# A reordered second half in a transformer layer with 8 experts: both first tiles from one weight set, the router interleaved with the output projection, and conversions with 16 KB descriptors

### What is the reference?

```python
def proj(W, bias):
    y = jnp.einsum('bsd,ed->bse', x, W) + bias
    return y.reshape(b, s, H, HD).transpose(0, 2, 1, 3)
...
attn = jax.nn.softmax(jnp.einsum('bhqd,bhkd->bhqk', q, k) * scale, axis=-1)   # q, k rotated
out = jnp.einsum('bhqk,bhkd->bhqd', attn, v)
return jnp.einsum('bsd,ed->bse', out, Wo) + bo
...
routing_weights = jax.nn.sigmoid(x @ Wg.T)             # 8 experts
_, top_k_index = jax.lax.top_k(routing_weights + bias, 2)
top_k_weights = top_k_weights / top_k_weights.sum(axis=-1, keepdims=True)
h1 = jnp.einsum('th,efh->tef', x, W1)                  # FFN = 1024
h3 = jnp.einsum('th,efh->tef', x, W3)
g = jax.nn.silu(h1) * h3 * expert_w[:, :, None]
out = jnp.einsum('tef,ehf->th', g, W2)
...
x = _layernorm(x + attention(x));  x = _layernorm(x + experts(x))
```

### What does the change do?

The slots use the sets in another order: slots 0 and 1 both take set a, slot 2 set b, and from there they alternate (`SEQ_SET`); the index arithmetic on DVE and its constants follow, with 7 more steps. The first loads of experts 0 and 7 and the first gathers are issued in another order and at other times. PE runs the transposes of a token tile and its router matmuls one tile apart, between half tiles of the output projection, and ACT alone does the copies between them, but for the second half of the last tile. `ybuf` has three buffers in place of four, some small tiles lie at other addresses, and the rank step on DVE no longer waits for the stores to `y_rows`. A conversion reads the 16 KB of a row with one descriptor in place of two of 8 KB.

```diff
-DS_OH, DS_ONP, DS_END = 15, 43, 58
+DS_OH, DS_ONP, DS_END = 15, 47, 65
 NSEQ = 23
+SEQ_SET = [0, 0] + [(n + 1) % 2 for n in range(2, NSEQ)]
+SEQ_IDX = [SEQ_SET[:n].count(SEQ_SET[n]) for n in range(NSEQ)]
...
-    ybuf = [at(f"ybuf{i}", kb * K, D, F32) for i, kb in enumerate((168, 176, 152, 160))]
+    ybuf = [at(f"ybuf{i}", (160 + 8 * i) * K, D, F32) for i in range(3)]
...
-    onp = at("onp", 160 * K, 16 * 128, BF16)
-    rhd = at("rhd", 164 * K, 16 * 5 * NSEQ, BF16)
-    jcm = at("jcm", 164 * K, 64 * 7, F32)
+    onp = at("onp", 56 * K, 16 * 128, BF16)
+    rhd = at("rhd", 60 * K, 16 * 5 * NSEQ, BF16)
+    jcm = at("jcm", 60 * K, 64 * 7, F32)
...
-    def pe_router(t, tt):
+    def pe_xT(t, tt):
 
         t.wait_ge(sem.dve_x1, tt + 1)
         if tt == 0:
             t.wait_ge(sem.act_ao, 2 * NH)
             t.wait_ge(sem.gld, 48)
         else:
-            t.wait_ge(sem.act_xT, tt)
-            t.wait_ge(sem.dve_xT, tt)
+            t.wait_ge(sem.act_xT, 2 * tt)
         for dc in range(NDC):
             ins = t.transpose(tbank(6 + dc // 8)[:, (dc % 8) * 128:(dc % 8) * 128 + 128],
                               A(x1b[tt % 2], dc * 128, 128), id_bf.ap())
             if dc % 8 == 7:
                 ins.then_inc(sem.pe_xT, 1)
+
+    def pe_router(t, tt):
         for dc in range(NDC):
-            if dc == 0:
-                t.wait_ge(sem.act_xT, tt + 1)
-            elif dc == 8:
-                t.wait_ge(sem.dve_xT, tt + 1)
+            if dc % 8 == 0:
+                if tt == 7 and dc == 8:
+                    t.wait_ge(sem.dve_xT, 1)
+                else:
+                    t.wait_ge(sem.act_xT, 2 * tt + dc // 8 + 1)
             ins = pe_mm(t, bank(4)[:, tt * 8:tt * 8 + 8], A(x1T, dc * 128, 128),
                         A(wg_sb, dc * NE, NE), tt == 0 and dc == 0, dc == NDC - 1)
         ins.then_inc(sem.pe_lg, 1)
...
-        for u in range(16):
-            pe_oproj(t, u)
-            if u % 2 == 1 and u > 1:
-                pe_router(t, u // 2 - 1)
+        for tt in range(8):
+            pe_oproj(t, 2 * tt)
+            if tt >= 2:
+                pe_router(t, tt - 2)
+            pe_oproj(t, 2 * tt + 1)
+            if tt >= 1:
+                pe_xT(t, tt - 1)
+        pe_router(t, 6)
+        pe_xT(t, 7)
         pe_router(t, 7)
         pe_dispatch(t)
...
-    def dve_x1T(v, tt):
-        v.wait_ge(sem.pe_xT, 2 * tt + 2)
-        if tt > 0:
-            v.wait_ge(sem.pe_lg, tt)
+    def dve_x1T(v):
+        v.wait_ge(sem.pe_xT, 16)
+        v.wait_ge(sem.pe_lg, 7)
         v.tensor_copy(A(x1T, 1024, 1024), tbank(7)).then_inc(sem.dve_xT, 1)
...
         v.wait_ge(sem.pe_rank, 1)
-        v.wait_ge(sem.yst, 16 * 4)
-        v.wait_ge(sem.yso, 16 * 5)
         v.tensor_copy(rk_.ap(), bank(5)[:, 0:72]).then_inc(sem.dve_step, 1)
...
-        v.tensor_scalar(u2_.ap(), A(en_, 7, 1), 2.0, -1.0, ALU.mult,
-                        ALU.add).then_inc(sem.dve_step, 1)
+        v.tensor_scalar(u2_.ap(), A(en_, 7, 1), 2.0, None, ALU.mult).then_inc(sem.dve_step, 1)
+        v.wait_ge(sem.dve_step, 33)
+        v.tensor_scalar(fr_.ap(), sq_.ap(), -1.0, 0.0, ALU.add,
+                        ALU.max).then_inc(sem.dve_step, 1)
         v.wait_ge(sem.dve_step, 34)
         v.tensor_scalar(od_.ap(), sq_.ap(), -2.0, u2_.ap(), ALU.mult,
                         ALU.add).then_inc(sem.dve_step, 1)
         v.wait_ge(sem.dve_step, 35)
-        v.scalar_tensor_tensor(sq_.ap(), sq_.ap(), 2.0, od_.ap(), ALU.mult,
-                               ALU.min).then_inc(sem.dve_step, 1)
+        v.tensor_tensor(fr_.ap(), fr_.ap(), sq_.ap(), ALU.add).then_inc(sem.dve_step, 1)
+        v.wait_ge(sem.dve_step, 37)
+        v.tensor_tensor(fr_.ap(), fr_.ap(), od_.ap(), ALU.min).then_inc(sem.dve_step, 1)
+        v.tensor_scalar(u2_.ap(), A(en_, 7, 1), 99.0, 15.0 - 16 * 99.0, ALU.mult,
+                        ALU.add).then_inc(sem.dve_step, 1)
+        v.wait_ge(sem.dve_step, 39)
+        v.scalar_tensor_tensor(sq_.ap(), fr_.ap(), u2_.ap(), fr_.ap(), ALU.is_ge,
+                               ALU.add).then_inc(sem.dve_step, 1)
...
-        v.tensor_tensor(ne_.ap(), ex, A(dcst, C_EXP, NSEQ),
+        v.tensor_scalar(u2_.ap(), A(en_, 7, 1), 17.0, None, ALU.max).then_inc(sem.dve_step, 1)
+        v.wait_ge(sem.dve_step, 50)
+        v.tensor_tensor(ne_.ap()[:, 0:3:2], A(dcst, C_EXP, 5)[:, 2:5:2], A(dcst, C_EXP, 2),
                         ALU.not_equal).then_inc(sem.dve_step, 1)
+        v.tensor_tensor(A(ne_, 1, 1), A(dcst, C_EXP + 3, 1), A(dcst, C_EXP + 2, 1),
+                        ALU.not_equal).then_inc(sem.dve_step, 1)
+        v.tensor_tensor(A(ne_, 3, NSEQ - 3), A(dcst, C_EXP + 5, NSEQ - 3),
+                        A(dcst, C_EXP + 3, NSEQ - 3), ALU.not_equal).then_inc(sem.dve_step, 1)
...
+            if tt > 0:
+                act_x1T(s, tt - 1, 0)
+                act_x1T(s, tt - 1, 1)
...
-            s.wait_ge(sem.pe_xT, 2 * tt + 1)
-            if tt > 0:
-                s.wait_ge(sem.pe_lg, tt)
-            s.copy(A(x1T, 0, 1024), tbank(6)).then_inc(sem.act_xT, 1)
             s.wait_ge(sem.dve_nmr, tt + 1)
-            s.activation(ybuf[tt % 4].ap(), ybuf[tt % 4].ap(), AF.Identity,
+            if tt == 7:
+                act_x1T(s, 7, 0)
+                s.wait_ge(sem.pe_lg, 8)
+                s.activation(sig.ap(), bank(4)[:, 0:64], AF.Exp,
+                             scale=-1.0).then_inc(sem.act_sig, 1)
+            s.activation(ybuf[tt % 3].ap(), ybuf[tt % 3].ap(), AF.Identity,
                          bias=A(m8, 4, 1), scale=A(m8, 3, 1)).then_inc(sem.act_yn, 1)
-        s.wait_ge(sem.pe_lg, 8)
-        s.activation(sig.ap(), bank(4)[:, 0:64], AF.Exp, scale=-1.0).then_inc(sem.act_sig, 1)
...
+    def act_x1T(s, tt, j):
+        s.wait_ge(sem.pe_xT, 2 * tt + j + 1)
+        if tt > 0:
+            s.wait_ge(sem.pe_lg, tt)
+        s.copy(A(x1T, j * 1024, 1024), tbank(6 + j)).then_inc(sem.act_xT, 1)
...
-                    max_dma_last_dim=8192).then_inc(sem.cv, 16)
+                    max_dma_last_dim=16384).then_inc(sem.cv, 16)
...
-        gr = n % 2
+        gr = SEQ_SET[n]
...
-        g.wait_ge(sem.act_ao, 2 * NH)
-        g.memset(A(ohx, 64, 8), 0.0).then_inc(sem.pool_z, 1)
         for c in range(2):
             pool_first(g, 0, c)
         pool_bias(g, 0)
         pool_bias(g, 1)
-        pool_first(g, 0, 2)
+        g.wait_ge(sem.pe_pv, 16 * NH)
+        for c in range(2, 4):
+            pool_first(g, 0, c)
+        g.wait_ge(sem.act_ao, 2 * NH)
+        g.memset(A(ohx, 64, 8), 0.0).then_inc(sem.pool_z, 1)
         for tt in range(2, 8):
             pool_bias(g, tt)
-        g.wait_ge(sem.yst, 16 * 4)
-        pool_first(g, 0, 3)
         g.wait_ge(sem.pe_o, 16)
-        pool_first(g, 1, 0)
-        pool_first(g, 1, 1)
+        for c in range(3):
+            pool_first(g, 1, c)
+        g.wait_ge(sem.cv, 16 * 72)
         g.wait_ge(sem.x1st, 16 * 4)
         g.wait_ge(sem.x1so, 16 * 4)
         g.wait_ge(sem.dve_step, DS_END)
         pool_gather(g, 0, lim_x)
-        g.wait_ge(sem.cv, 16 * 72)
         for c in range(4):
-            g.wait_ge(wls[0][c], 16)
-            pool_weights(g, 0, c, lim_w)
-        pool_first(g, 1, 2)
-        pool_first(g, 1, 3)
-        for c in range(4, 6):
-            pool_first(g, 0, c)
+            pool_next(g, 0, c, lim_w)
         g.wait_ge(sem.pe_xgT, 2)
         pool_gather(g, 1, lim_x)
+        g.wait_ge(sem.yst, 16 * 4)
+        g.wait_ge(sem.yso, 16 * 5)
+        pool_first(g, 0, 4)
+        g.wait_ge(sem.pe_h1, 1)
+        for c in range(2):
+            pool_weights(g, 1, c, lim_w)
+        g.wait_ge(sem.pe_xgT, 4)
+        pool_gather(g, 2, lim_x)
+        g.wait_ge(sem.pe_h3, 1)
+        for c in range(2, 4):
+            pool_weights(g, 1, c, lim_w)
+        pool_first(g, 0, 5)
         for c in range(4, 6):
-            pool_first(g, 1, c)
-        for c in range(4):
-            g.wait_ge(wls[1][c], 16)
+            pool_next(g, 0, c, lim_w)
+        pool_first(g, 1, 3)
+        g.wait_ge(sem.pe_xgT, 6)
+        pool_gather(g, 3, lim_x)
+        for c in range(2):
+            pool_next(g, 2, c, lim_w)
+        g.wait_ge(sem.pe_h1, 2)
+        for c in range(2):
+            pool_weights(g, 3, c, lim_w)
+        pool_scatter(g, 0, lim_y)
+        for c in range(2, 4):
+            pool_next(g, 2, c, lim_w)
+        g.wait_ge(sem.pe_w2, 4)
+        for c in range(4, 6):
             pool_weights(g, 1, c, lim_w)
-        for n in range(2):
-            for c in range(4, 6):
-                g.wait_ge(wls[n][c], 16)
-                pool_weights(g, n, c, lim_w)
-        for n in range(NSEQ):
+        pool_first(g, 1, 4)
+        g.wait_ge(sem.pe_h3, 2)
+        for c in range(2, 4):
+            pool_weights(g, 3, c, lim_w)
+        pool_first(g, 1, 5)
+        for n in range(2, NSEQ):
             if n + 2 < NSEQ:
                 g.wait_ge(sem.pe_xgT, 2 * (n + 2))
                 pool_gather(g, n + 2, lim_x)
```

(93 more changed lines are left out.)

### What did one profiled run look like?

How to read it: one execution, slowest core, us unless ns; L and a number is a source line. 1 busy time by engine, 2 the same in 40 slices (tenths; PEclk the granted TensorE clock), 3 DMA queues, 4 the chain that set the end, 5 groups by cost and what they waited for, 6 DMA issues and landing times.

```text
span 1953.3 us, 23996 instructions; the slowest of 8 cores (1908.7 to 1953.3 us)
## 1 busy us (share of the span) xinstructions
PE 1531.4 (78%) x8305; PEld 792.0 (41%) x8305; DVE 783.6 (40%) x1101; ACT 628.7 (32%) x838; POOL 335.5 (17%) x363
## 2 busy tenths in 40 slices
PE   4789999989799897998537773319978969789970
PEld 2445555545455454553113332104433434344430
DVE  0277777756677564777503225001111101101104
ACT  0156566645455454555501111001111111111114
POOL 4010101000000000101120100213322324223310
PEclk8999999999999898999868886659988989899985
DMA  9999999999999999999996326993598996999539
GB/s 121 173 120 116 117 120 113 120 113 123 116 115 120 114 120 115 115 115 111 185 199 159 120 83 133 173 167 65 144 299 248 296 284 159 295 278 239 149 47 362
DMA packets 73316, 310.74 MB, mean 159 GB/s; under 512 B 19568, under 2 KB 19696, under 8 KB 57456
## 3 DMA queue, kind: packets, MB, share of 16 engines
q0 software_dynamic: 66000, 267.03, 81.2%
q1 hardware_dynamic: 7200, 42.18, 5.7%
HBM read 607.03 MB, written 121.63 MB: 373 GB/s over the span
## 4 chain that ended last, share of the span: by engine, by line
PE 62%; DMA 20%; another core or an unknown queue 6%; issue 4%; DVE 4%; ACT 3%; POOL 1%; ACTq 0%; DVEq 0%; POOLq 0%; SPq 0%
PE pb L274 60%; DMA y_rows<-ost,sidx 9%; DMA xg<-x_rows,gidx 6%; DMA xT<-x_t 4%; ACT ex L989 1%; DVE fst L891 1%; DVE acc L626 1%; PE pb L490 1%; ACT ybuf L1040 1%; ACT ost L1076 1%; DMA y_rows<-ybuf 1%; DVE mx L588 1%; PE pb L515 0%; POOL xT L1139 0%
## 5 line engine op out<-in xcount | busy, mean ns | idle before, releaser
L274 PE MATMUL pb<-xT,wqk 128*128 128x512 bf16 x1536 | 397.2, 394 | 91.4 <-DMA wqk<-wqk_t 52.8
L989 ACT ACTIVATE ex<-pb,mq 128x1024 bf16<-128x1024 f32 x256 | 284.9, 1116 | 294.2 <-PE pb L274 287.7
L626 DVE TENSOR_TENSOR acc<-acc,ex 128x1024 f32<-128x1024 f32 x224 | 273.8, 1222 | 111.3 <-ACT ex L989 108.1
L274 PEld LDWEIGHTS pb<-xT,wqk 128*128 128x128 bf16 x1536 | 153.1, 101 | 282.7 <-issue 119.8
L274 PE MATMUL pb<-wv,xT 128*128 128x256 bf16 x2048 | 257.5, 276 | 1.5 <-ACT vbuf L957 1.3
L274 PEld LDWEIGHTS pb<-wv,xT 128*128 128x128 bf16 x2048 | 201.6, 99 | 59.9 <-issue 6.0
L1076 ACT ACTIVATE ost<-pb,gate 128x512 f32<-128x512 f32 x92 | 62.5, 688 | 361.7 <-PE pb L274 204.6
L274 PE MATMUL pb<-xT,aoT 128*128 128x512 bf16 x512 | 138.6, 439 | 43.1 <-DMA xT<-wo_t 42.8
L274 PE MATMUL pb<-w_b,xgT 128*128 128x512 bf16 x704 | 157.0, 381 | 19.4 <-DMA w_b<-we_bf,widx 19.4
L274 PE MATMUL pb<-w_a,xgT 128*128 128x512 bf16 x768 | 170.3, 380 | 0.2 <-DVE xgT L874 0.2
L274 PE MATMUL pb<-ex,vbuf 128*128 128x512 bf16 x512 | 153.7, 382 | 7.6 <-ACT ex L989 7.6
(11 more groups left out here) (148 smaller groups left out, 1398.2 us busy)
## 6 DMA issues: line engine op xcount, KB each, us to landing
we_bf<-we_t POOLq DMA_DIRECT2D x72, 1024.0 KB, 96.5
wqk<-wqk_t POOLq DMA_DIRECT2D x15, 1024.0 KB, 78.6
w_a<-we_t POOLq DMA_DIRECT2D x6, 2048.0 KB, 53.9
w_b<-we_t POOLq DMA_DIRECT2D x6, 2048.0 KB, 40.5
xT<-x_t POOLq DMA_DIRECT2D x32, 256.0 KB, 38.3
xT<-wo_t POOLq DMA_DIRECT2D x8, 1024.0 KB, 85.4
ybuf<-x_rows SPq DMA_DIRECT2D x8, 1024.0 KB, 10.7
y_rows<-ybuf SPq DMA_DIRECT2D x8, 1024.0 KB, 3.9
```

Of the source, the lines that this page charges most:

```text
L274: return t.matmul(o, lhsT, rhs, start=first, stop=last, skip_group_check=True)
L626: v.tensor_tensor(acc.ap(), acc.ap(), ex[i % 4].ap(), ALU.add).then_inc(sem.dve_acc, 1)
L989: s.activation(ex[i % 4].ap(), pb[spair(h, kc)].ap(), AF.Exp, bias=mq[h % 2].ap(), scale=SCALE).then_inc(sem.act_exp, 1)
```

### How long did it take before?

| | us |
|---|---|
| median of 3 runs | 1958.45 (1954.9 to 1963.19) |
| the profiled execution | 1955.3, span 1953.3 |
| spans of the 8 cores | 1908.7 to 1953.3 |
| PE busy | 1531.4 (78%) |
| DVE, ACT, POOL busy | 783.6, 628.7, 335.5 |

### What was predicted before the run?

The prediction took PE's waits from the output projection to the third slot, not matmuls, as the bound where the change acts. Terms of 30, 10 and 53.7 us made about 94: 1958 - 94 + 15 - 5 = 1874 us, range 1835 to 1915.

### Faster or slower?

Faster: a run takes 5.1% less time than it did.

| | before | changed |
|---|---|---|
| median, us | 1956.68 (4 runs) | 1857.56 (4 runs, 1850.62 to 1866.07) |
| ratio | | 0.9494, 95% interval 0.9439 to 0.9549 |
| spans of the cores, us | 1908.7 to 1953.3 | 1819.0 to 1851.6 |
| PE busy | 1531.4 (78%) | 1512.6 (82%) |

A forecast was written before the change was run, and what follows sets the result against it.

The forecast's parts named there:

- Router waits: Router transposes waiting for copies and matmuls of the same tile: run one tile apart, nearly all vanish, about 30 us saved.
- The wait for the stores to y_rows: Rank step on DVE: its 11.8 us wait for these stores goes, 10 us net of added DVE steps.
- 7 extra DVE steps: Small added steps on DVE, claimed to give back about 2 us of the rank step's saving.
- The first slots: Slot 1 no longer needs set b: 34.3 us wait for gathered rows and 19.4 us for set b go, together 53.7 us.
- 19.4 us "on set b": Part of the first slots' credit: wait for set b itself, gone because slot 1 no longer needs it.
- 15 us given back: Taken off in all for the first gather behind more loads, lost spare queue time and later waits for weights.
- The first gather: Its 21.9 us wait now stands behind three expert 7 loads, not one or two; part of the 15 us.
- The later slots: Denser schedule uses up spare queue time, adding weight waits within the 15 us; sets changing at different slots credited 5 us.
- The 43.1 us at 1440 us: Wait where both sets change expert together; may shrink as they now change at different slots, credited 5 us.
- Descriptors: Conversions in the attention: queue full at 118 GB/s, halving descriptors leaves bytes the same, counted as nothing, either sign possible.

### Why the forecast had the right size, and which of its steps missed

The forecast was 84 us of gain (1874 us); 99 us came (1857.56 us, ratio 0.9494, 0.9439 to 0.9549). The main cause of the measured gain is in two parts. PE no longer stops between the output projection and the router: with the router alone put back, the kernel lost 49 us (ratio 0.9752 against 0.9498; the latter is the changed kernel with 8 KB descriptors, measured on the same chip, which stands for it here). And in the first slots fewer DMAs that PE is waiting for stand behind float32 weight loads in POOL's queue: with the old slot order and the old order of issue put back, it lost 39 us (0.9701 against 0.9498). Together they make 88 of the 97 us on that chip.

- **Router waits, 30 us forecast: right, but only half of what this stage gave.** The waits on x1T copies went from 37.6 to 2.1 us on the slowest core, with 2.5 us of a new wait for the normed rows: 33 us. The stage from the output projection to the rank step gave 59 us in the mean of the 8 cores (242.6 to 183.9). Two terms were missing from the sum:
  - *The clock, about 13 us.* Each token tile had waits of up to 4.4 us for a copy, and the output projection's 512 matmuls were busy 138 us before and 126 us after in the mean of the cores, 439 and 408 ns each. The granted clock from the start of the output projection to the rank step was 0.76 of full speed before, 0.83 after and 0.79 with the router alone put back (core 2); so PE spent less time at 1.2 GHz and more at 2.4 GHz. With the router alone put back the matmuls took 437 ns again, so the waits are the cause. The section "What's actually happening" of the Trainium skill's page "TensorE: Matmul & The Clock Gate" says that the clock is set by how busy PE has been recently; these runs agree, with 437 ns against 408.
  - *The loads of wo, 10 us.* PE waited for them 47.8 us before and 37.6 us after (mean of the cores). Part of it is no gain: PE's wait for DVE's last cast of the attention grew from 3.9 to 8.7 us, and the loads of wo, issued before that, came further meanwhile. With the bias additions moved back behind the attention, the wait for the cast fell to 4.0 us, the wait for wo rose to 41.6 us, and the time stayed (ratio 0.9501). So the delay was taken back in the next wait. The other 6 us have an open cause: they stayed with the bias additions put back, and with the router put back alone (38.9 us). In the mean of the cores the loads took 136 us from the first issue to the last landing before and 129 to 133 us in every other kernel.
- **The wait for the stores to y_rows, 10 us forecast: mis-sized, 4 us.** The chain of waits gave 11.80 us to that store, but a chain gives to the releaser all the time back to its own start. DVE was busy with the top-2 steps for most of it. What it really waited stands in the waits of DVE from 1090 to 1330 us of the kernel before:

```profile
DVE rk__111 L769 <- DMA y_rows<-ybuf: 4.2, 1, 4.2
```

  PE's wait behind it went from 16.0 to 12.1 us, and the time from the rank step to gather 0 from 20.2 to 16.7 us. With the 7 extra DVE steps left out it was 16.0 us: they cost 0.7 us, not 2.
- **The first slots, 54 us less 15: right in size (39 us) by luck, wrong in its reason.** The forecast credited the order of the sets: slot 1 does not need set b. With the slots alternating again, but early loads and a new order of issue, 31 of the 38 us that the stretch from gather 0 to gather 4 loses under the old order stayed gained (130.4, 99.1, 92.7 us); the order of the sets is worth some 6 us. Nor is it the place of the gather: with gather 1 behind three float32 loads again the stretch took 102.6 us, as PE's wait moved from the weights to the rows (one of 21.6 us in place of three, 19.0 us together). Nor is it how full the queue was ahead of the slots: in the 100 us up to gather 0 the DMA share of core 2 was 0.45 in the kernel before and 0.70 in the changed one, but 0.68 in the kernel that lost the 39 us.

  What is left shows in the waits of the kernel before. Its 19.4 us "on set b" were read as waiting for the weights of set b, and were not. POOL and PE on core 7:

```profile
1226.07 1.61 POOL L1098 DMA_DIRECT2D w_b<-we_t  x2
...
1242.22 1.08 POOL L1110 DMA_INDIRECT xg<-x_rows,gidx  x1 [13.06 <-PE pb L490]
1243.30 1.55 POOL L1098 DMA_DIRECT2D w_b<-we_t  x2
1245.11 1.05 POOL L1104 DMA_INDIRECT w_b<-we_bf,widx  x1 [0.27 <-issue]
```

```profile
1290.53 1.86 PE L490 MATMUL pb<-id_bf,xg 128*128 128x128 bf16 x16 [34.27 <-DMA xg<-x_rows,gidx]
1311.79 8.52 PE L274 MATMUL pb<-w_b,xgT 128*128 128x512 bf16 x32 [19.40 <-DMA w_b<-we_bf,widx]
```

  The third and fourth piece of set b, issued at 1226 us, landed by 1263.6 us and the rows at 1290.4 us. The fifth and sixth piece, issued at 1243 us and needed only at the end of slot 1, landed at 1301.7 and 1311.5 us. Behind them stood slot 1's own indirect pieces. They move nothing, as the expert stays, but PE counts them before it starts: the first landed at 1311.7 us, 66.5 us after its issue, and PE started. All 8 cores of the kernel before have this wait, 18.4 to 22.2 us. From the kernel with the old order of issue to that with gather 1 behind three loads, core 2's waits fell by 28.5 us: 21.3 us on weights, as no load stands between slot 1's pieces and the gather any more, and 12.2 us on the second rows, as one of four loads runs ahead of gather 0, where it costs the first rows 5.0 us. The stretch fell by 27.8 us in the mean of the cores. This split is read from waits; no run moved the last two pieces of set b alone.
- **15 us given back: the sum fits, the items were not seen.** The first gather was to wait longer behind three loads of expert 7 in place of one or two; in fact three float32 loads are issued just ahead of it in both kernels (before, one of expert 0 and two of expert 7), and PE waited 21.9 us for it before and 18.7 us after. The later slots were to pay for lost idle time of the queue, and also to gain 5 us by fewer expert changes at once: from the issue of the fifth gather to that of the last the cores took 461.2 us before and 460.0 us after, so neither shows. The 43.1 us at 1440 us was again the length of a DMA in the chain; PE's own wait for those rows was 9.0 us.
- **Descriptors, counted as nothing: right.** With 8 KB put back alone the ratio was 0.9498 (0.9477 to 0.9518) against 0.9494. The stretch from 200 to 400 us moved 23.6 MB at 118 GB/s with 5396 packets and with 3217. The Trainium skill's page "DMA: Bandwidth & Descriptors", section "Where 436 GB/s comes from", gives about 358 GB/s as the HBM limit of a core. An estimate by it: the 118 GB/s are the written side (4.4 KB a packet where a descriptor reads 8 KB); what is written was read at twice the size, 236 GB/s, and most of it was written to HBM again, which makes up to 354 GB/s. That would explain the indifference, but no run here varied the HBM traffic, so the reason stays open.

Summed over the mean of the cores, 59 us of the output projection and router, 4 of the dispatch, 39 of the first slots and nothing of the later ones, less the 7 us by which the attention ends later, make the 95 us of the mean span. Against the forecast of 84 us, the router's stage gave 29 us more (23 of them the clock and the loads of wo, which had no term), the store wait was taken 6 us too large, the 5 us of the later slots did not come, and the 7 us in the attention had no term. That the total came out near the forecast is in part luck: the misses have both signs.

### What carries over to other kernels?

Where a wait of some us recurs between long groups of matmuls, count its length and then the matmuls around it again: here 33 us of waits carried 13 us of lower clock. Before crediting a new order of use, look at what stands ahead of the awaited DMA in its queue, down to transfers that move nothing but are counted: two loads issued before they were needed held slot 1's empty pieces, and with them PE, for 18 to 22 us, and the new order of issue was worth five times the new order of use. Among loads that are all needed soon, which one goes first only renames the wait. Size a wait by the waiting engine's own idle time and not by the chain, and a delay ahead of a stage that waits for loads by what those waits lose.

### What did the runs show of the hardware?

DVE slowed down while POOL worked on SBUF, and POOL with it. In the changed kernel POOL adds the bias to the first rows while DVE ends the attention; the timeline of DVE, and then of POOL, on core 2:

```profile
941.41 19.98 DVE L636 TENSOR_TENSOR acc<-acc,ex 128x1024 f32<-128x1024 f32 x12 [0.85 <-ACT ex L1008]
961.56 4.73 DVE L643 CAST accb<-acc 128x1024 bf16<-128x1024 f32 x1 [0.17 <-DVE acc L636]
```

```profile
948.11 5.55 POOL L1282 TENSOR_TENSOR ybuf<-ybuf,bo_b 128x2048 f32<-128x2048 f32 x1 [28.17 <-DMA ybuf<-x_rows]
960.31 5.43 POOL L1282 TENSOR_TENSOR ybuf<-ybuf,bo_b 128x2048 f32<-128x2048 f32 x1 [6.65 <-DMA ybuf<-x_rows]
```

With the additions moved behind the attention, the same core has:

```profile
933.39 15.85 DVE L636 TENSOR_TENSOR acc<-acc,ex 128x1024 f32<-128x1024 f32 x12 [0.85 <-ACT ex L1008]
949.41 0.69 DVE L643 CAST accb<-acc 128x1024 bf16<-128x1024 f32 x1 [0.17 <-DVE acc L636]
```

Twelve additions took 19.98 us in place of 15.85 (19.96 to 20.00 on seven of the 8 cores), and the cast that began 1.3 us after POOL's second addition ended 0.5 us after that ended, 4.73 us in place of 0.69 (so on three of the 8 cores); POOL's addition took 5.4 to 5.6 us in place of 4.5. The Trainium skill's page "GPSIMD Engine Reference" lists, in its specifications, the SBUF interfaces as shared with VectorE, with contention for instructions in a 2-port mode or with two SBUF inputs; the trace agrees, with 4.1 us over the additions and 4.0 us at the cast.
